# A front re-ordered in an early-fusion kernel: weight loads on two queues, tokens of two images at a time, a first search in two halves, and the second group's spectral mix with 32x32 stationaries

## The edit

There are five edits. (1) The fc0 weights are loaded first on SyncE's queue after the first memset alone, the other tokenizer constants on ScalarE's queue, and the 74 loads of the later stages are issued after group 0's layers instead of before them. (2) Group 0's tokens are made for images 0 and 1 first (`tokens_a`), alone; those of images 2 and 3 (`tokens_b`) are woven into the window of the first pair's front. (3) The very first search runs as heads 0 to 3 and then heads 4 to 7, and GpSimd waits for indices by four heads. (4) Group 1's mix uses 32x32 stationaries as group 0's does. (5) Counters of semaphores follow.

```diff
-         "tokens": [3.5] * (GB * ROWQ),
+         "tokens": [3.5] * (GB * ROWQ), "tokens_a": [2] * ROWQ, "tokens_b": [2] * ROWQ,
...
-    alone = [[whole("rnn", "moe", "att", "pk")],
+    alone = [[whole("rnn", "moe", "att", "pk"), whole("tokens_b")],
...
-        def tp_layer(g, l): return T_GROUP * g + T_LAYER * l
+        def tp_group(g): return 0 if isinstance(g, int) and g == 0 else T_GROUP * g + ROWQ
+        def tp_layer(g, l): return tp_group(g) + T_LAYER * l
         def mm_last(g): return M_GROUP * g + M_IN + LAYERS * M_LAYER
-        def tp_last(g): return T_GROUP * g + LAYERS * T_LAYER
+        def tp_last(g): return tp_group(g) + LAYERS * T_LAYER
+        def rows_stored(g): return 16 if isinstance(g, int) and g == 0 else 16 * (2 * g + 2) + 16
...
-                else: e.wait_ge(row_out, 16 * 2 * GB * g + 16)
+                else: e.wait_ge(row_out, rows_stored(g))
...
+        def sp_half_tokens(e, pr):
+            for n in range(2):
+                yield ROWQ // 2 * (n + 1) - 0.05
+                e.wait_ge(tp_out, CREDIT + tp_last(0) + ROWQ * pr + ROWQ // 2 * (n + 1))
+                e.dma_start(tok[2 * pr:2 * pr + 2, HALF * n:HALF * n + HALF], ROW[0:2, :]).then_inc(row_out, 16)
...
-            beside = 1 if isinstance(g, int) and g == 0 else SIDE_BY_SIDE
+            beside = 1 if isinstance(g, int) and g <= 1 else SIDE_BY_SIDE
...
+        def t_half_tokens(e, pr):
+            mb, tb, n0 = mm_last(0), tp_last(0), ROWQ * pr
+            def first(c):
+                p = mm_slot(e, mb, n0 + c)
+                e.matmul(p[:, :], FW1[:, pr, :], IMG[:, 0, 512 * c:512 * c + 512], start=True, stop=True).then_inc(mm_full, 1)
+            yield 0
+            e.wait_ge(mm_out, CREDIT + mb + n0)
+            first(0)
+            for c in range(ROWQ):
+                yield c
+                if c + 1 < ROWQ: first(c + 1)
+                yield c + 0.7
+                t = tp_slot(e, tb, n0 + c)
+                e.wait_ge(mm_out, CREDIT + mb + n0 + c + 1)
+                fence(e)
+                e.matmul(t[0:2, :], FW2[:, pr, 2 * pr:2 * pr + 2], FHID[:, c % 2, :], start=True, stop=True).then_inc(tp_full, 1)
+
...
+        def a_half_tokens(e, pr):
+            for c in range(ROWQ):
+                yield c + 0.4
+
+                e.wait_ge(tp_full, CREDIT + tp_last(0) + ROWQ * pr + c - 1)
+                evac(e, mm_last(0), ROWQ * pr + c, FHID[:, c % 2, :], (slice(None), slice(None)), ACT.Gelu, bias=FB1[:, :])
...
+        def v_half_tokens(e, pr):
+            for c in range(ROWQ):
+                yield c + 0.9
+                n = ROWQ * pr + c
+                e.wait_ge(tp_full, CREDIT + tp_last(0) + n + 1)
+                if c % (ROWQ // 2) == 0:
+
+                    e.wait_ge(row_out, 16 * (n // (ROWQ // 2)) + 16)
+                k = c % (ROWQ // 2)
+                e.tensor_scalar(ROW[0:2, 512 * k:512 * k + 512], TP[n % 2][0:2, :], FB2[0:2, :], None, ALU.add).then_inc(tp_out, 1)
...
         def sp_setup(e):
             credits(e, ["x_in", "stored"])
             e.sem_inc(row_out, 16)
-            e.wait_ge(zeroed, 11)
+            e.wait_ge(zeroed, 1)
+            for a in range(Q4):
+                e.dma_start(FW0[3 * a:3 * a + 3, 32 * a:32 * a + 32], fc0[0:3, :]).then_inc(first_in, 16)
+                e.dma_start(FB0[32 * a:32 * a + 32, :], fc0[3, :].rearrange("(a b) -> a b", b=1)).then_inc(first_in, 16)
+        def a_setup(e):
+            e.wait_ge(zeroed, 3)
             def load(d, s, **k):
                 e.dma_start(d, s, **k).then_inc(tokenizer_in, 16)
+            for d, s in ((ID, ident_in), (F1, f1), (F2, f2), (G3, g3), (G4, g4)):
+                load(d[:, :], s)
             for a in range(Q4):
-                load(FW0[3 * a:3 * a + 3, 32 * a:32 * a + 32], fc0[0:3, :])
-                load(FB0[32 * a:32 * a + 32, :], fc0[3, :].rearrange("(a b) -> a b", b=1))
                 load(FW1[32 * a:32 * a + 32, a // 2, 64 * (a % 2):64 * (a % 2) + 64], fc1[0:WID, :])
                 load(FW2[64 * (a % 2):64 * (a % 2) + 64, a // 2, a:a + 1], fc2[0:64, :])
                 load(FB2[a:a + 1, :], fc2[64:65, :])
             for a in range(2):
                 load(FB1[64 * a:64 * a + 64, :], fc1[WID, :].rearrange("(a b) -> a b", b=1))
-            for d, s in ((F1, f1), (F2, f2), (G3, g3), (G4, g4), (ID, ident_in)):
-                load(d[:, :], s)
-        N_TOKENIZER = 5 * Q4 + 2 + 5
+        N_TOKENIZER = 3 * Q4 + 2 + 5
...
-            e.wait_ge(row_out, 16 * 2 * GB * g + 16)
+            e.wait_ge(row_out, 48 if isinstance(j, int) and j == 0 else rows_stored(g))
...
-                if u % H == 0: e.wait_ge(*event("kept_idx", i, u // H + 1))
+                if u % 4 == 0: e.wait_ge(*event("kept_idx", i, u // 4 + 1))
...
+            def search(t, h0, h1, at0, f):
+                heads = slice(h0, h1)
+                nh8 = h1 - h0
+                lists = [(p, h) for p in range(2) for h in range(h0, h1)]
                 e.drain()
...
+                e.tensor_tensor(FS[:, heads, :], FV[:, heads, :], FV[:, heads, 0:1].to_broadcast([128, nh8, TOPK]), ALU.subtract); e.drain()
+                if h1 == H: e.drain().then_inc(S["shift_top"], 1)
+                yield at0 + f * 5.5
+                e.tensor_copy(PF[:, heads, :], FP[:, heads, :]); e.drain()
+                lookups = [k for k in LOOKUPS if h0 <= k[0] < h1]
...
+                e.tensor_copy(IDX[:, t, heads, :], PF[:, heads, :])
+                e.drain().then_inc(S["kept_idx"], 1 if nh8 < H else 2)
+            for t in range(NT3):
+                yield TOP_STEPS * t
+                e.wait_ge(*emptied("front", j, "simA", t))
+                fence(e)
+                if t == 0 and isinstance(j, int) and j == 0:
+                    yield from search(t, 0, H // 2, TOP_STEPS * t, 0.5)
+                    yield from search(t, H // 2, H, TOP_STEPS * (t + 0.5), 0.5)
+                else:
+                    yield from search(t, 0, H, TOP_STEPS * t, 1)
                 if t == NT3 - 1:
...
-        def rounds(e, sections, mixers, loads=lambda e: None):
+        def rounds(e, sections, mixers, loads=lambda e: None, constants=lambda e: None):
...
             run([[whole("coords")]], 0, 0, None)
-            loads(e)
+            constants(e)
             with e.Fori(0, LAYERS // 2) as l:
                 run([[whole(*LAYER_0, *LAYER_1)]], 0, 0, 2 * l)
-            run([[whole("tokens")]], 0, 0, None)
+            loads(e)
+            run([[whole("tokens_a")]], 0, 0, None)
             mixers(e)
             alone, beside = first_rounds()
             run(alone, -1, 1, 0)
...
-            rounds(e, QUEUE, lambda e: None, sp_mixers)
+            rounds(e, QUEUE, lambda e: None, sp_mixers, lambda e: e.wait_ge(zeroed, 11))
...
+            def constants(e):
                 e.wait_ge(tokenizer_in, 16 * N_TOKENIZER)
...
+                a_setup(e)
+                e.wait_ge(first_in, 16 * 2 * Q4)
+            def constants(e):
                 e.wait_ge(tokenizer_in, 16 * N_TOKENIZER); e.wait_ge(zeroed, 11)
...
         @block.tensor
         def _(e):
             def before(e):
+                e.wait_ge(first_in, 16 * 2 * Q4)
+            def constants(e):
                 e.wait_ge(tokenizer_in, 16 * N_TOKENIZER); e.wait_ge(zeroed, 11)
             def mixers(e):
                 e.wait_ge(const_in, 16 * NLOADS); e.wait_ge(zeroed, 12)
             before(e)
-            rounds(e, TENSOR, mixers)
+            rounds(e, TENSOR, mixers, constants=constants)
 
 
 # ---- launch: the layouts of the inputs, and one core ----
```

More of the change, by code:

```diff
@@ L309, in early_fusion @@
         PER = {"x_in": 80, "normed": 4, "shifted": 1, "exped": 1, "one_hot": 1, "h_kept": 1, "maxed": 24, "masked": 12,
-               "rden": 2, "shift_top": NT3, "exp_top": NT3, "kept_idx": NT3, "kept_wt": NT3, "kept_x": 1,
+               "rden": 2, "shift_top": NT3, "exp_top": NT3, "kept_idx": 2 * NT3, "kept_wt": NT3, "kept_x": 1,
                "gather_free": NT3 * H, "weighted": 1, "maxed5": 12, "scaled5": 6, "out_sb": 1, "stored": 16, "multiplied": NT3 * H}
@@ L313, in early_fusion @@
         gath = [sem(f"gathered{r}") for r in range(RING)]
-        tokenizer_in, const_in, zeroed = sem("tokenizer_weights_in"), sem("mixer_weights_in"), sem("buffers_zeroed"); mask_rows = sem("mask_rows_set")
+        first_in = sem("first_weights_in"); tokenizer_in, const_in, zeroed = sem("tokenizer_weights_in"), sem("mixer_weights_in"), sem("buffers_zeroed"); mask_rows = sem("mask_rows_set")
         sw_used = sem("sw_first_half_used"); coords_in = sem("coords_in"); sw_in = [sem("sw_in0"), sem("sw_in1")]; conv_in = sem("conv_in")
@@ L617, in v_tokens @@
                 if n % (ROWQ // 2) == 0:
-                    e.wait_ge(row_out, 16 * (2 * GB * g + n // (ROWQ // 2)) + 16)
+                    e.wait_ge(row_out, rows_stored(g) + 16 * (n // (ROWQ // 2)))
                 c = n % (ROWQ // 2)
```

(53 more changed lines are left out.)

## What the kernel has to compute

```
x = coords @ fc0_w + fc0_b
for (sw, cw, cb) in 4 layers:
    x_ft = rfft2(x)[:, :, :20, :20]
    x1   = irfft2(einsum('bixy,ioxy->boxy', x_ft, sw))      # the spectral mix: 32x32 per mode
    x    = gelu(x1 + conv1x1(x, cw) + cb)
tokens = gelu(x @ fc1_w + fc1_b) @ fc2_w + fc2_b            # 4096 numbers = 64 rows of 64 per image
h = concatenate([tokens, txt], axis=1)                      # 192 rows of 64 per image
h = h + rnn(norm(h)); h = h + moe(norm(h)); h = h + attention(norm(h))
# product keys: for each row, 8 heads:
scores, idx = top16(q @ keys)  in each of 2 halves of 64 keys
final, pk   = top16(all pairs of the two lists)             # 16 rows of a table of 32768
k, v        = softmax(final) @ keys_table[ind], softmax(final) @ values_table[ind]
h = h + causal_attention(q, k, v) @ Wo
```

## The kernel as it stood

| what | value |
|---|---|
| median of 3 runs | 8583.4 us |
| the profiled execution's own time, and its span | 8587.36 us, 8585.5 us |
| GpSimd busy, gathers, idle before them | 5937.5 us, 6144, 2590.9 us |
| TensorE busy, VectorE busy, ScalarE busy | 6138.6, 4933.7, 3293.3 us |
| input map of group 0, its first ScalarE operation | from 21.94 us, at 24.09 us |
| first spectral weights of group 0 issued | 71.82 us |
| group 0's layers end, tokens end | 403.28 us, 435.06 us |
| the first pair's front | 442 to 592 us |
| the first tile's search | 593.88 to 643.73 us |
| in 643 to 700 us: TensorE busy, its granted clock | 54.79 of 57 us, 0.50 |
| in 940 to 1000 us: the same | 57.79 of 60 us, 0.59 |
| in 1120 to 1240 us: VectorE busy | 110.78 of 120 us |
| gathers in 2100 to 4100, in 8100 to 8585 us | 1576, 348 |

### Its profile

The page is one execution under the profiler, slowest core; times in us unless marked ns, Lnnn a source line. Parts: engine busy times, 40 slices in busy tenths (PEclk is TensorE's granted clock), DMA queues, the critical chain, the costliest instruction groups (busy, mean ns, idle before and its releaser), DMA issues.

```text
span 8585.5 us, 111803 instructions
## 1 busy us (share of the span) xinstructions
PE 6138.6 (71%) x30064; PEld 4636.8 (54%) x30064; DVE 4933.7 (57%) x16123; ACT 3293.3 (38%) x9885; POOL 5943.7 (69%) x6159
## 2 busy tenths in 40 slices
PE   6869979787887879687887879787886875233222
PEld 5648656666565647666565656656465652122112
DVE  1246484947566574847566574857667473646522
ACT  1213334444443444434443444444443443333232
POOL 0007667777777777777777777777777777777775
PEclk7765666666766666566766666566766665555555
DMA  1102222222222222222222222222222222121111
GB/s 30 17 4 65 52 53 58 59 61 60 63 60 58 60 59 61 60 61 60 62 59 58 59 60 61 60 61 60 60 60 58 61 59 53 52 53 52 52 53 41
DMA packets 660626, 471.64 MB, mean 55 GB/s; under 512 B 560624, under 2 KB 561008, under 8 KB 659632
## 3 DMA queue, kind: packets, MB, share of 16 engines
q0 software_dynamic: 196608, 403.05, 17.8%
q1 hardware_dynamic: 463344, 60.87, 4.5%
HBM read 461.32 MB, written 2.10 MB: 54 GB/s over the span
## 4 chain that ended last, share of the span: by engine, by line
POOL 59%; issue 20%; PE 14%; DVE 4%; SPq 1%; DVEq 1%; ACT 1%; DMA 1%; POOLq 0%; ACTq 0%
POOL GATH L700 59%; PE MM L477 3%; PE MM L492 1%; DVE KV L923 1%; PE PB L1320 1%; PE PB L1308 1%; PE PB L1256 1%; PE PB L1287 1%; PE MM L429 1%; PE MM L513 1%; PE MM L516 1%; PE PB L1328 1%; PE MM L452 1%; PE TP L486 1%; SPq L371 0%
## 5 line engine op out<-in xcount | busy, mean ns | idle before, releaser
L700 POOL DMA_INDIRECT GATH<-in_table,IDX x6144 | 5937.5, 966 | 2590.9 <-issue 2505.0
L916 ACT ACTIVATE GATH<-GATH,WT 128x128 f32<-128x128 f32 x6144 | 1884.1, 390 | 1966.9 <-DMA GATH<-in_table,IDX 1966.1
L923 DVE TENSOR_REDUCE KV<-GATH 128x128 f32<-128x2048 f32 x384 | 1392.0, 3625 | 1165.3 <-ACT GATH L916 1157.7
L477 PE MATMUL MM<-SPEC,SW 128*128 128x8 f32 (+1 forms) x8800 | 1150.8, 288 | 103.0 <-DMA SW<-in_sw 68.9
L477 PEld LDWEIGHTS MM<-SPEC,SW 128*128 128x128 f32 (+1 forms) x8800 | 1143.0, 248 | 141.1 <-issue 138.3
L586 DVE COPY TURN<-TP 80x512 f32<-80x512 f32 (+1 forms) x512 | 345.1, 684 | 451.5 <-PE TP L509 275.0
L1423 PE MATMUL PB<-AREA 128*64 128x64 f32 (+1 forms) x2304 | 320.3, 300 | 392.1 <-ACT AREA L1198 391.9
L1423 PEld LDWEIGHTS PB<-AREA 128*64 128x64 f32 (+1 forms) x2304 | 257.7, 194 | 474.4 <-issue 426.0
L429 PE MATMUL MM<-F,TURN 128*128 128x80 f32 x2048 | 371.1, 341 | 197.4 <-DVE TURN L586 192.4
L429 PEld LDWEIGHTS MM<-F,TURN 128*128 128x128 f32 x2048 | 341.9, 252 | 249.4 <-issue 186.6
L545 ACT ACTIVATE U<-MM 128x320 f32<-128x320 f32 (+1 forms) x416 | 218.8, 526 | 636.7 <-PE MM L429 388.1
(11 more groups left out here) (223 smaller groups left out, 10065.5 us busy)
## 6 DMA issues: line engine op xcount, KB each, us to landing
GATH<-in_table,IDX POOLq DMA_INDIRECT x6144
SW<-in_sw SPq DMA_DIRECT2D x1280, 40.0 KB
CONV<-in_cwb SPq DMA_DIRECT2D x128, 4.0 KB
CONV<-in_cwb SPq DMA_DIRECT2D x128, 0.1 KB
U<-in_xT SPq DMA_DIRECT2D x16, 96.0 KB
out<-OUTB SPq DMA_DIRECT2D x16, 96.0 KB, 1.9
W1E<-in_w SPq DMA_DIRECT2D x1, 512.0 KB
W2E<-in_w SPq DMA_DIRECT2D x1, 512.0 KB
```

What stands on the lines that cost most here:

```text
L477: m = e.matmul(pv[r, :, k, :], SW[r, half, k % HM, w:w + WID * beside], Sv[r, :, c * MODES + k, :], start=True, stop=True)
L700: e.indirect_dma_start(GATH[:, r, k, :], None, table, bass.IndirectOffsetOnAxis(IDX[:, u // H, u % H, k:k + 1], 0)).then_inc(gath[r], 16)
L916: m = e.activation(GATH[:, r, k, :], GATH[:, r, k, :], ACT.Copy, scale=WT[:, u // H, u % H, k:k + 1])
L923: e.tensor_reduce(KV[:, u // H, :, u % H, :], GATH[:, u % RING, :, :].rearrange("p k (c d) -> p c d k", c=2), AX.X, ALU.add).then_inc(S["g ...
```

## Forecast, written ahead of the run

The prediction took GpSimd's gathers to bound the kernel: first gather's start, 6144 issues, waits for VectorE's sums, a tail. First gather 49 us earlier plus 40 us fewer waits, 89 us and a few for the clock: 8489 us, range 8455 to 8525.

## On the chip

Run time went down by 0.83%.

The changed kernel took 8507.98 us (median of 6 runs, 8502.9 to 8518.4) against 8583.72 us for the one before (6 runs, 8578.38 to 8587.3): ratio 0.9917, 95% interval 0.9907 to 0.9927, 76 us shorter. The profiled execution of the new kernel took 8502.9 us with a span of 8501.0 us, 84.5 us shorter than the span before.

What follows compares the result with a forecast made beforehand.

Steps and rivals of the forecast that it cites:

- the two movable terms: GpSimd: the first gather's start (643.73 us), forecast about 49 us earlier, and waits for VectorE's sums, forecast 40 us less.
- The head of the kernel: Kernel's front: ScalarE's first output from 25.39 to about 13 us, and TensorE's 9.35 us wait for spectral weights gone.
- the two terms: Loads at the front: 12 us from ScalarE's earlier first output, 11 us from the weight wait and some starvation after it.
- 2 us booked: Group 0's tokens: half of them saves 16 us; woven matmuls and GELU table reloads in the first pair's front return 14.
- the step that failed: First search, 593.88 to 643.73 us: half as long before the first gather, so 24 us gained.
- the term that was too small: Group 1's mix: TensorE regains some 30 us per layer, four layers; waits fall from 84 to about 45: 40 us.
- what earlier gathers would ask: GpSimd's waits: gathers starting 24 us earlier ask for VectorE's sums sooner, set against the mix's gain, no size of its own.
- a clock that recovers: Whole kernel: a few us more beyond the 89 us if the clock recovers.

## Review

### Why the prediction was right in its number, and wrong in its parts

**The measured cause.** Two of the edits carry the 76 us. The 32x32 stationaries in the spectral mix of group 1 (the second four images) alone made the kernel before 53 us shorter (8529.2 against 8582.6 us), and taking them out of the changed kernel made it 59 us longer (8567.1 against 8508.0 us). The order of the loads alone gave 32 us (8550.4 us). Beside these two, the half tokens gave nothing that can be measured (8507.8 us against 8512.8 us with whole tokens, ranges overlapping), and the split search gave nothing either: with the first search whole again the kernel took 8502.2 us against 8508.0 us. The sum 53 + 32 is 85 us where 76 were measured. The record shows the rest: the new loads with the wide mix took 8550.4 us alone and 8567.1 us together with the split search and the half tokens, so these two edits cost 17 us there, and their ranges do not overlap. From there the narrow mix brought it to 8508.0 us. The split search lengthens the first search by 8.3 us, which is a likely part of this cost; it was not separated from that of the half tokens.

**What sets the end.** The prediction wrote the time as the first gather's start, plus the issues, plus GpSimd's waits for VectorE's sums. That is true as bookkeeping, but the two movable terms are not independent. Up to about 1420 us (1500 us before the change) the ring of four units is held again and again by VectorE's sums, and each wait puts GpSimd back on VectorE's timing. Over eight profiled executions the last gather came 7265 to 7278 us after the end of the second window that holds group 1 (the windows are the stretches in which the layers of group 1 are merged with the first pairs' work), while the first gather to the last took 7836 to 7928 us. So the end follows the windows, not the first gather.

**The head of the kernel: right.** It was forecast that ScalarE's first output moves by 12 us; it moved from 25.39 to 11.79 us, 13.6. It was forecast that the first mix loses its 9.35 us wait for spectral weights, and some starvation after it, another 11 us. The first spectral weights were issued at 71.82 us and are now issued at 26.48 us, and the first mix starts 25.0 us earlier, 11.4 us more than the first output. The tokens, behind all four layers, start at 403.3 and 405.5 us in the two profiles with the old order and at 371.9 to 377.0 us in the six with the new: 29 us on average, against the 23 of the two terms. Under-sized, but of the right mechanism. The Trainium skill (DMA: Bandwidth & Descriptors, section "Issuing engines are not separate DMA queues") says that issuing on several engines saves only the time in which a sequencer issues. The traces agree: 27 loads on one queue were issued from 6.79 to 18.97 us and the input map's load behind them at 19.01 us; now SyncE issues 8 of them from 0.97 to 3.8 us and the input map's at 3.87 us, while ScalarE's queue issues the other 19 from 1.27 to 10.40 us. Of these 15.1 us, 5.8 us have another reason: SyncE starts at 0.97 instead of 6.79 us, since it waits for the first signal of the memsets instead of all eleven. The 74 later loads end their issue at 375.5 us, before the tokens end at 388.7 us, so nothing waits for them.

**The tokens: 2 us booked, none measured.** Forecast: 16 us less alone, 14 us back in the front, so 2 us. The size of the give-back was close, and both reasons given for it, matmuls in the chain's order and reloaded tables, are in the trace. On one chip the tokens lasted 16.9 instead of 32.0 us and the front 160.4 instead of 143.7 us: net nothing. The front is one chain in which TensorE is busy 70% of the time, and matmuls put into its order lengthened it by their full busy time (17.0 us for 16.7 us). ScalarE's table loads rose from 1 to 6 in that stretch, 1.28 us each. The Trainium skill (ScalarE: Activation LUTs, section "What ACT_TABLE_LOAD costs") gives 1283 ns for a load, which the trace confirms; how much of this lies on the chain was not separated.

**The split search: the step that failed.** Forecast: 24 us, since the search before the first gather becomes half as long. The first gather did come 26 us earlier, at 581 us instead of the 607 us with a whole search, and the waits for sums rose from 35.0 to 63.5 us. The prediction saw this ("gathers that start 24 us earlier ask for sums sooner") and still booked the 24 us as its own term, next to waits that fall by 40 us. They fell by 22 us. The lead was spent at the ring: 24.6 us of it were left at the 257th gather, 7.3 us at the 321st and none at the 385th. The whole search took 48.8 us and the two halves together 57.1 us.

**The mix: the term that was too small.** The wide mix (128x128 stationaries) kept TensorE busy 43 us per layer without a gap. The narrow one (32x32) took 28.4 us, with TensorE busy in 14.0 us of it. So TensorE got 29 us back per layer, where 30 were forecast, and the layer's own chain 14.7 us, where 10 were forecast. The prediction booked 40 us for this, net of what earlier gathers would ask, as waits that fall; alone the edit was worth 53 us. It also took TensorE to be over 90% busy where the waits lie: that holds for 940 to 1000 us (57.79 of 60 us), but in 1120 to 1240 us it was busy 100.08 of 120 us, and 48 of the 85.9 us of waits lie after 1120 us. From the first search to the end of group 1's windows, the wide mix took 672 and 673 us with a whole search and 675 us with a split one; the narrow mix took 621 and 623 us with a whole search and 626 to 634 us with a split one. So it is worth 41 to 52 us there, in four layers. In the two kernels where only this was changed the waits moved with it: 85.9 to 36.8 us, and 119.6 against 63.5 us. The Trainium skill (TensorE: Matmul & The Clock Gate, section "The mechanism" of Part 3) says that small matmuls at different tile positions overlap. The trace agrees: 80 matmuls that last 196 ns each by their median took 1.25 us together.

**The clock was no cause of the mix's gain.** TensorE's granted clock was 0.50 in the wide mix and 0.50 in the narrow one. In the first window of group 1 it was 0.60 before (643 to 861 us) and 0.63 after (605 to 801 us), and over the whole span 0.628 and 0.630: the few us that were booked for a clock that recovers do not show.

**Why the number still held.** Forecast 8489 us, measured 8508 us, inside 8455 to 8525. That it held is in part luck. The forecast booked 23 us for the loads, 2 for the tokens, 24 for the split search, 40 for the mix net of earlier gathers, and some 5 for the clock. The loads alone gave 32 and the mix alone 53, 22 us more than booked, and this covered most of the 31 us that the other three did not give; the split search and the half tokens cost some us besides.

### What to carry to other kernels

When a ring couples a producer to a consumer, ask after which wait the producer last restarts: an edit that only starts the producer earlier was worth nothing here, because such a wait followed, and one that shortened the consumer's windows was worth at least its full size (49 to 52 us there, 53 us at the end). Test for it by looking at the place of the last wait, not at the sum of the waits. Work that is moved beside a chain is free only if it fills idle time that the order of the instructions lets it have; look at whether the busy time it adds equals the length it adds.

### What was not expected of the hardware

The same instructions took a different time at another granted clock (each figure is the mean of a stretch in which the clock goes between its two levels). Between the tokens and the first search two kernels had the same code, and the profiled execution of the kernel before was the slower one. Stretches of the kernel before and of the kernel before with the narrow mix:

```profile
442.00:593.90 151.90, 109.57 (x339) 65.95 (x340) 40.90 (x146) 28.78 (x83) 0.00 (x0) 0.58 0.00 0
```

```profile
444.00:588.60 144.60, 101.87 (x339) 62.64 (x340) 40.90 (x146) 28.63 (x83) 0.00 (x0) 0.62 0.00 1
```

The same 339 matmuls took 109.57 us at a clock of 0.58 and 101.87 us at 0.62, and the stretch was 7.3 us longer. All seven other profiles took 182.6 to 183.8 us from the start of the tokens to the search, that of the kernel before 190.6 us. A difference of 7 us between two single profiles is therefore not yet the effect of an edit: the half tokens looked like a gain of 7 us for just this reason.
